# Products in row groups, three slots for four tiles, and one table finished before the other, in a graph network kernel on one core

## The chip, the cores and the metric

One Trainium2 chip, of which the program uses one core. The metric is the device time of one execution in microseconds. It is given as the median of several runs; one further execution was recorded by the hardware profiler, and every row below is from that one.

## The reference, cut to what matters

The inputs are 3,125 nodes with 256 features (`x`), 50,000 edges (`src`, `dst`, sorted by `dst`), 64 attributes per edge and a weight per edge. Two graph layers follow each other. The first gathers `x[src]`, weights it, sums it per `dst`, multiplies by a 256 x 256 matrix, and normalises. The second is the one that matters here:

```python
m_in = jnp.concatenate([h[src], h[dst], edge_attr], axis=1)
m = relu(m_in @ eW1 + eb1) @ eW2 + eb2
agg = jax.ops.segment_sum(m, dst, num_segments=h.shape[0])
h_upd = mlp(jnp.concatenate([h, agg], axis=1), nW1, nb1, nW2, nb2)
return layer_norm(h + h_upd, ln_gamma, ln_beta)
```

Since `eW1` has three blocks of rows, `m_in @ eW1` is `A[src] + B[dst] + edge_attr @ eW1c`, with A = h @ eW1a and B = h @ eW1b computed once per node (512 columns each). The sum over `dst` is taken after the ReLU and before `eW2`.

## The kernel before, in words

Edges are padded to 392 tiles of 128. All data is float32. The program has three stages; the change touches the middle one, in `message_sum(True)`.

**The first layer** ends at about 475 us in the profiled execution. `message_tables` (L252 to L275), on VectorE, makes the first node of each tile's window (`mbase`) and `nwin`, the negative of window start minus partition number, among other tables.

**Heads (A and B).** Loads of the partial tables come in seven parts of 1, 2, 3, 4, 5, 5 and 5 blocks of 128 nodes. VectorE adds them (L1225 to L1227) and makes the statistics; `shift` (L1250) is what ScalarE's `norm` (L1325) waits for. For each of the 25 blocks TensorE transposes h (L1396), ScalarE copies that (L1330), and TensorE makes A and B for the block, two products each over 512 columns (L1406). `ab_ops` (L1039 to L1045) is the order written out by hand: A blocks, with a B block behind every second one, and the remaining B blocks at the end. ScalarE copies each result out of PSUM (L1336) into a ring of six, and SP stores it to DRAM (L1153). VectorE clears `sumT` meanwhile (L1264), 12,800 columns.

**Messages.** Tiles are worked on in quads (four tiles, 98 of them) and octets (four windows of 32 nodes; an octet has 8 tiles in the first 256 tiles, where a window serves two tiles, and 4 tiles in the last 136, where each tile has its own). There are 32 octets in the first part and 34 in the second. For a tile:

- POOL gathers its 128 rows of A from DRAM by `src` (L1208) into one of 22 buffers; four of these share memory with the weights of A and B, and gather t waits until tile t - 22 has been summed.
- SP brings, once a quad, the destinations of the four tiles on 32 partitions (`dst_rows`, L1128), the windows of B (32 rows of 512, L1173: two a quad in the first part, four in the second, each behind a read of its address), and the features of the four tiles on 64 partitions (`features`, L1136).
- ScalarE makes the pick matrix, 32 rows that are one where the window's row is the tile's destination, in two steps: `square` (L1357) and `pick` (L1363), one of each per window.
- TensorE's `prod` (L1421 to L1431) multiplies pick rows, 64 feature rows and a row of ones (97 rows in all) with the window of B, the edge weights and the bias in 97 rows of `rhs`, over 512 columns, into one of six PSUM banks. It waits until the tile five before it has been joined (`PB` is 6).
- VectorE's `join` (L1281) adds the gathered rows of A; ScalarE's `relu` (L1367) follows.
- TensorE's `sums` (L1441) sums the tile over its window with a 128 x 32 selection matrix (`hots`, L1275, on VectorE). Four tiles of four windows go into the four quarters of one bank, side by side. A round has one tile of each window; octets of the first part have two rounds.
- When the octet is done, ScalarE copies the bank (`evac`, L1373), TensorE transposes it (`turns`, L1447), and VectorE adds the four windows into `sumT` (`add`, L1299), one behind each of four joins.

Each engine's order is written out by hand over a step s from 0 to 399. At step s TensorE issues the product of tile s + 5, then the sums due at s, then the transposes due at s. An octet whose last tile is l has its last round at l + 1, its copy at l + 2, its transposes at l + 3 and its adds at l + 3 to l + 6. VectorE at step s joins tile s, then makes the selection matrices of tiles s + 8 to s + 11 when s is a multiple of 4 (in a buffer of 16 tiles, so they wait for the sums of tiles s - 8 to s - 5), then does the adds due.

**The last stage** (L1488 onwards) runs the node MLP and normalisations. It begins when `sumT` is complete.

Of the kernel before, what the change touches and what calls it, by code (L numbers as in the profile page):

```python
# [33 lines left out]
P = 128  # L34
# [16 lines left out]
def build(nc, a, out, n_nodes, n_tiles):  # L51
# [14 lines left out]
    LEAD = 8  # L66
# [29 lines left out]
    start_at = {w[0]: [b] for b, w in enumerate(sum_tiles)}  # L96
# [29 lines left out]
    with ctx:  # L126
# [63 lines left out]
        nwin = sb(ctx, "nwin", [P, n_tiles])  # L190
# [61 lines left out]
        def message_tables(dve, s_tab, first_pass):  # L252
# [9 lines left out]
            if first_pass:  # L262
                step(dve.tensor_copy(mbase[:, :], first_b[:, :]))
# [781 lines left out]
        assert sorted(ab_ops) == sorted([(z, b) for z in "AB" for b in range(NB)])  # L1045
# [40 lines left out]
        def message_sum(first_pass):  # L1086
            st = ExitStack()
            with st:
                tag = "a" if first_pass else "b"
                lhs = sb(st, "lhs_m" + tag, [P, 4 * NQ, P])  # L1090
                rhs = sb(st, "rhs_m" + tag, [P, 8, HID])
                drow = sb(st, "drow_m" + tag, [SW, 4 * ND_Q, P], I32)
# [12 lines left out]
                with nc.Block() as block:  # L1105
                    @block.sync
                    def _(sp):
# [10 lines left out]
                        def edge_weights():  # L1118
                            for g in range(8):
                                sp.dma_start(rhs[SW:SW + EA, g, :], a["eW1"][2 * D:2 * D + EA, :]).then_inc(m_wc, 16)  # L1120
                                sp.dma_start(rhs[SW + EA:SW + EA + 1, g, :], a["eb1"]).then_inc(m_wc, 16)

                        def dst_rows(k):
                            t = 4 * k
                            q = t % (4 * ND_Q)
                            if k >= ND_Q:
                                sp.wait_ge(m_sq, t + 4 - 4 * ND_Q)
                            sp.dma_start(drow[:, q:q + 4, :], a["dst_row"][:, t * P:(t + 4) * P].rearrange("o (j e) -> o j e", e=P)  # L1128
                                         .broadcast_to([SW, 4, P])).then_inc(m_drow[k % ND_Q], 16)

                        def features(k):
                            t = 4 * k
                            q = t % (4 * NQ)
                            if k >= NQ:
                                sp.wait_ge(m_prod, t + 4 - 4 * NQ)
                            sp.dma_start(lhs[SW:SW + EA, q:q + 4, :], a["eaT"][:, t * P:(t + 4) * P].rearrange("f (j e) -> f j e", e=P)  # L1136
                                         ).then_inc(m_ea[k % NQ], 16)

                        if first_pass:
                            for c in range(5):  # L1140
# [23 lines left out]
                        for k in range(QT):  # L1164
# [3 lines left out]
                            for b in sorted(set(sum_of[t:t + 4])):  # L1168
                                at = sp.snap(sp.value_load(mbase_i[0:1, sum_tiles[b][0]:sum_tiles[b][0] + 1],
                                                           min_val=0, max_val=NP - W) * HID)  # L1170
                                if b >= 8:
                                    sp.wait_ge(m_prod, sum_tiles[b - 8][-1] + 1)
                                sp.dma_start(rhs[0:SW, b % 8, :], B_f[bass.ds(at, SW * HID)].rearrange("(n c) -> n c", c=HID)  # L1173
                                             ).then_inc(m_win[b % 8], 16)
# [37 lines left out]
                    def _(dve):  # L1212
# [54 lines left out]
                        dve.memset(lhs[SW + EA:SW + EA + 1, :, :], 1.0).then_inc(m_tab, 1)  # L1267
                        dve.wait_ge(m_tab, 2 if first_pass else MT + 1)
# [456 lines left out]
```

## Time and profile before

| what | us |
|---|---|
| median of 3 runs | 1377.42 |
| lowest and highest | 1374.12, 1382.03 |
| profiled execution, its own time | 1375.27 |
| profiled execution, its span | 1373.4 |
| TensorE busy, share of span | 1141.2, 83% |
| VectorE, ScalarE, POOL busy | 779.0, 672.8, 769.5 |
| mean granted TensorE clock | 0.933 of full |

Busy time on an engine is the union of its instructions as recorded. A float32 product is two records on TensorE, one for each pass over the 512 columns. Ends of TensorE's records are modelled, so starts are the better measure. In a row of the timeline the second number is the time from the start of the first to the end of the last of the instructions merged there, `x8` says how many, and a bracket names idle time before them and what ended it. PE is TensorE, PEld its weight loads, DVE VectorE, ACT ScalarE, SPq the DMA issues of SyncE's queue.

### The profile page before, as it was taken

How to read it: one execution, taken by the hardware profiler on the slowest of the kernel's cores; microseconds unless marked ns; L12 is line 12 of the kernel's file. 1: busy time of each engine (PE TensorE's matmuls, PEld its weight loads, DVE VectorE, ACT ScalarE, POOL GpSimd, SP SyncE). 2: the span in 40 equal slices, each digit the busy share in tenths (PEclk: the TensorE clock that was granted, in tenths of full speed). 3: DMA queues.
4: the chain of work that ended last, by engine and by line, in shares of the span. 5: the costliest groups of instructions: out<-in, count | busy, mean ns of one | idle time of the engine just before them, and what ended most of it. 6: DMA issues, size and time to landing. Idle time of an engine off the chain costs nothing. (4 is left out here: it accounts for less than half of the span.)

```text
span 1373.4 us, 21415 instructions
## 1 busy us (share of the span) xinstructions
PE 1141.2 (83%) x4757; PEld 514.8 (37%) x4757; DVE 779.0 (57%) x2205; ACT 672.8 (49%) x1668; POOL 769.5 (56%) x649
## 2 busy tenths in 40 slices
PE   5477777777889348879999999999999899699996
PEld 4344333333666213333222222222233333255654
DVE  8399889988433075305555555555566566233454
ACT  2356445444233124436776677777787787111011
POOL 0188888888888410063676776777666563213222
PEclk9779889889999769999999999999999999899998
DMA  9778777767887488285888888888998885000000
GB/s 343 246 122 139 123 119 127 115 102 122 123 122 112 68 278 281 111 295 150 255 256 254 254 251 266 265 263 260 272 272 261 242 267 173 26 23 24 25 16 32
DMA packets 134057, 242.15 MB, mean 176 GB/s; under 512 B 23492, under 2 KB 72005, under 8 KB 133148
## 3 DMA queue, kind: packets, MB, share of 16 engines
q0 software_dynamic: 62512, 136.01, 43.0%
q1 hardware_dynamic: 70444, 94.28, 22.6%
q10 hardware_dynamic: 960, 10.35, 1.9%
q8 instruction: 43, 0.70, 0.2%
q14 instruction: 98, 0.80, 0.2%
HBM read 184.00 MB, written 56.56 MB: 175 GB/s over the span
## 5 line engine op out<-in xcount | busy, mean ns | idle before, releaser
L1430 PE MATMUL ps_p_ma<-rhs_ma,lhs_ma 97*128 97x512 f32 x784 | 406.5, 629 | 33.9 <-DVE gatA L1281 17.0
L1208 POOL DMA_INDIRECT gatA<-A_scratch,sci x324 | 309.9, 956 | 202.1 <-PE ps_s_ma L1441 84.1
L830 POOL DMA_INDIRECT table_scratch<-msg_q,idx_q x204 | 333.2, 1633 | 83.9 <-issue 57.8
L1367 ACT ACTIVATE gatA<-gatA 128x512 f32<-128x512 f32 x324 | 200.4, 619 | 118.0 <-DVE gatA L1281 117.8
L1281 DVE TENSOR_TENSOR gatA<-ps_p_ma,gatA 128x512 f32<-128x512 f32 x324 | 214.8, 681 | 62.0 <-PE ps_p_ma L1430 61.6
L1430 PEld LDWEIGHTS ps_p_ma<-rhs_ma,lhs_ma 97*128 97x128 f32 x784 | 122.8, 191 | 273.1 <-issue 186.9
L750 PE MATMUL ps_k_d<-kr_d,lw_d 128*128 128x250 f32 (+3 forms) x376 | 147.7, 510 | 69.3 <-DVE M L608 35.6
L1299 DVE TENSOR_TENSOR M<-ps_s_ma,M 128x128 f32 x264 | 75.3, 285 | 133.5 <-PE ps_s_ma L1447 130.6
L1357 ACT ACTIVATE lhs_ma<-drow_ma,nwin 32x128 f32<-32x128 int32 (+1 forms) x264 | 116.1, 440 | 11.8 <-DMA drow_ma<-in_dst_row 11.7
L750 PEld LDWEIGHTS ps_k_d<-kr_d,lw_d 128*128 128x128 f32 x376 | 70.3, 217 | 123.0 <-ACT lw_d L672 68.8
L686 ACT COPY msg_q<-ps_m_q 128x1024 f32<-128x1024 f32 x51 | 51.6, 1012 | 126.0 <-DMA table_scratch<-msg_q,idx_q 70.7
L1441 PE MATMUL ps_s_ma<-gatA,hot_ma 128*32 128x512 f32 x648 | 101.7, 609 | 3.8 <-ACT gatA L1367 3.8
L1566 ACT ACTIVATE uT<-ps_z,nb 128x512 f32<-128x512 f32 (+1 forms) x28 | 18.0, 641 | 164.2 <-PE ps_z L1537 164.2
L1406 PE MATMUL ps_p_ma<-wab,aggd 128*128 128x512 f32 x200 | 93.3, 611 | 0.0
L1363 ACT ACTIVATE lhs_ma<-lhs_ma 32x128 f32<-32x128 f32 (+1 forms) x264 | 90.8, 344 | 0.4
L1275 DVE TENSOR_TENSOR hot_ma<-iota,relS 128x128 f32<-128x128 f32 x98 | 27.8, 285 | 106.2 <-PE ps_s_ma L1441 106.1
L792 PE MATMUL ps_g_d<-xkd,mt_d 128*128 128x256 f32 x300 | 76.1, 393 | 14.1 <-DVE aggd L617 10.0
L593 DVE TENSOR_SCALAR kr_d<-iotaK,key,w_c 128x250 f32<-128x250 f32 (+3 forms) x188 | 85.0, 474 | 3.2 <-PE ps_k_d L750 3.2
L1653 POOL TENSOR_TENSOR rstd<-vare,half 128x4 f32<-128x4 f32 (+1 forms) x14 | 14.5, 1033 | 125.1 <-DVE vare L1600 125.1
L1208 POOL DMA_INDIRECT wab<-A_scratch,sci x68 | 65.0, 956 | 29.3 <-issue 15.5
L665 ACT ACTIVATE sq_d<-iotaK,nlo 128x128 f32<-128x128 f32 x188 | 74.1, 394 | 0.0
L573 DVE SCALAR_TENSOR_TENSOR junk_q<-srow_q,src_c,tri 128x128 f32<-128x128 int32 x204 | 67.6, 343 | 0.0
(154 smaller groups left out, 1458.7 us busy)
## 6 DMA issues: line engine op xcount, KB each, us to landing
rhs_ma<-B_scratch SPq DMA_DIRECT2D x264, 64.0 KB
srow_q<-in_src_row SPq DMA_DIRECT2D x51, 256.0 KB, 4.1
lhs_ma<-in_eaT SPq DMA_DIRECT2D x98, 128.0 KB
table_scratch<-M ACTq DMA_DIRECT2D x3, 3328.0 KB, 16.0
win_q<-xk_scratch SPq DMA_DIRECT2D x204, 32.0 KB
A_scratch<-wts SPq DMA_DIRECT2D x25, 256.0 KB, 2.1
B_scratch<-wts SPq DMA_DIRECT2D x25, 256.0 KB, 4.1
drow_ma<-in_dst_row SPq DMA_DIRECT2D x98, 64.0 KB
```

Source lines behind the costliest of these rows:

```text
L593: dve.tensor_scalar(kr[:, t % 4, 0:n], iotaK[:, 0:n], key[:, t:t + 1], w_c[:, t:t + 1], ALU.is_equal, ALU.mult).then_inc(d_kr, 1)
L750: pe.matmul(ps_k[:, g % 2, 0:n], lw[:, t % 4, :], kr[:, t % 4, 0:n], start=t == dense_tiles[g][0], stop=t == dense_tiles[g][-1]).then_inc( ...
L792: pe.matmul(ps_g[:, 0:D], mt[:, u % 3, z * P:(z + 1) * P], xkd[:, c, :], start=c == 0, stop=c == KT - 1).then_inc(d_gm, 1)
L830: pool.indirect_dma_start(table[table_of[i]][:, :], bass.IndirectOffsetOnAxis(ap=idx[:, i % (4 * IQ):i % (4 * IQ) + 1], axis=0), msg[:, s, ...
L1208: pool.indirect_dma_start(gat(t), None, A_d[:, :], bass.IndirectOffsetOnAxis(ap=sci[:, t:t + 1], axis=0)).then_inc(m_gat[t % NGAT], 16)
L1281: dve.tensor_tensor(gat(t), ps_p[:, t % PB, :], gat(t), ALU.add).then_inc(m_join, 1)
L1357: act.activation(lhs[0:SW, q:q + n, :], drow[:, d:d + n, :], ACT.Square, bias=nwin[0:SW, t:t + 1]).then_inc(m_sq, n)
L1363: act.activation(lhs[0:SW, q:q + n, :], lhs[0:SW, q:q + n, :], ACT.Relu, bias=1.0, scale=-1.0).then_inc(m_pick, n)
L1367: act.activation(gat(t), gat(t), ACT.Relu).then_inc(m_relu, 1)
L1406: mm = pe.matmul(ps_p[:, i % PB, :], aggd[:, b, c * P:(c + 1) * P], (wa if z == "A" else wb)[:, c, :], start=c == 0, stop=c == 1)
L1430: pe.matmul(ps_p[:, t % PB, :], lhs[0:SW + EA + 1, t % (4 * NQ), :], rhs[0:SW + EA + 1, b % 8, :], start=True, stop=True).then_inc(m_prod, 1)
L1441: pe.matmul(ps_s[j * SW:(j + 1) * SW, o % 2, :], hot[:, t % (4 * NQ), :], gat(t), start=r == 0, stop=r == len(sum_tiles[4 * o]) - 1).then_ ...
```

## The change

- **Three slots for a quad.** `prod` is gone; `quad(k)` issues eight products for four tiles. A tile's product is now two that accumulate in its bank: the features (64 rows) and the picks (32 rows). Features of tiles 0, 1 and 2 of the quad lie on partitions 0 to 63, those of tile 3 on 64 to 127; picks of tiles 0 and 1 on 64 to 95, those of tiles 2 and 3 on 96 to 127. The order is features 0 and 3; features 1, picks 0 and 2; picks 1, features 2, picks 3. The first pair waits for two free banks, the next for two more, for the picks and for the windows.
- **The banks** are given out by a list instead of tile number modulo 6: quad k takes the four that have been free longest, and waits for the join that frees each.
- **TensorE's order.** Quad 0 first, then at step s the sums due, and behind them, when s is a multiple of 4, quad s / 4 + 1; then the transposes. Before, a product preceded the sums at each step.
- **Loads.** Destinations come as two DMAs of 32 partitions by two tiles, features as two (three tiles and one), windows into partitions 64 to 95 and 96 to 127 of `win` (as many as before). The edge weights are two DMAs instead of sixteen, with the bias as a separate one on all partitions.
- **ScalarE.** `square` and `pick` work on 64 partitions, one pick and one or two squares per quad.
- **The bias** is added when B is copied out of PSUM; that copy is now VectorE's (`tensor_tensor` with `ebias`), and the row of ones and its memset are gone. VectorE does it behind the clearing of `sumT`.
- **A ahead of B.** `ab_ops` is all A blocks, then all B blocks. ScalarE normalises block b + 2 before it copies A's block b.
- **Tables.** `nwin` is made for 64 partitions in two instructions, after two of one column each for the partition numbers.

```diff
-    LEAD = 8
@@ tables
-            dve.tensor_scalar(nwin[:, :], mbase[:, :], pid[:, :], -1.0, ALU.add, ALU.mult)
+            for g in (2, 3):
+                rows = slice(g * SW, (g + 1) * SW)
+                dve.tensor_scalar(nwin[rows, :].rearrange("p (k j) -> p k j", j=2),
+                                  mbase[rows, :].rearrange("p (k j) -> p k j", j=4)[:, :, 2 * (g - 2):2 * (g - 2) + 2],
+                                  -1.0, pidn[rows, :], ALU.mult, ALU.add)
@@ order of A and B, banks
-        ab_ops = []
-        for b in range(NB):
-            ab_ops.append(("A", b))
-            if b % 2 and b >= 3:
-                ab_ops.append(("B", (b - 3) // 2))
-        ab_ops += [("B", b) for b in range((NB - 3) // 2, NB)]
+        bank_of, bank_after, free = [0] * n_tiles, [0] * n_tiles, [(j, -1) for j in range(PB)]
+        for t in range(0, n_tiles, 4):
+            for j, (bank, last) in zip((0, 3, 1, 2), free[:4]):
+                bank_of[t + j], bank_after[t + j] = bank, last + 1
+            free = free[4:] + [(bank_of[t + j], t + j) for j in range(4)]
+        ab_ops = [(z, b) for z in "AB" for b in range(NB)]
@@ loads (SP)
-                            sp.dma_start(drow[:, q:q + 4, :], ...broadcast_to([SW, 4, P])).then_inc(m_drow[k % ND_Q], 16)
+                            for g in range(2):
+                                sp.dma_start(drow[(2 + g) * SW:(3 + g) * SW, q:q + 2, :], ...
+                                             .broadcast_to([SW, 2, P])).then_inc(m_drow[k % ND_Q], 16)
-                            sp.dma_start(lhs[SW:SW + EA, q:q + 4, :], a["eaT"][:, t * P:(t + 4) * P]...
+                            sp.dma_start(lhs[0:EA, q:q + 3, :], a["eaT"][:, t * P:(t + 3) * P]...
+                            sp.dma_start(lhs[EA:2 * EA, q, :], a["eaT"][:, (t + 3) * P:(t + 4) * P]).then_inc(m_ea[k % NQ], 16)
@@ VectorE
-                        dve.memset(lhs[SW + EA:SW + EA + 1, :, :], 1.0).then_inc(m_tab, 1)
+                        if first_pass:
+                            for i in range(NB, 2 * NB):
+                                dve.wait_ge(n_ab, i + 1)
+                                ...
+                                dve.tensor_tensor(ring[:, i % NR, :], ps_p[:, i % PB, :], ebias[:, :], ALU.add).then_inc(n_ev, 1)
@@ ScalarE
-                            for i, (z, b) in enumerate(ab_ops):
-                                if z == "A" and b + 1 < NB:
+                            for b in range(NB):
+                                if b + 1 < NB:
                                     transposed(b + 1)
-                                evacuated(i)
-                                if z == "A" and b + 2 < NB:
+                                if b + 2 < NB:
                                     norm(b + 2)
+                                evacuated(b)
@@ TensorE
+                            pe.wait_ge(m_ea[k % NQ], 32 * (k // NQ) + 32)
+                            free(0)
+                            free(3)
+                            feature(0, True)
+                            feature(3, True)
+                            free(1)
+                            free(2)
+                            pe.wait_ge(m_pick, t + 4)
+                            for u in places(k):
+                                pe.wait_ge(m_win[u % 8], 32 * (u // 8) + 32)
+                            feature(1, True)
+                            picked(0, False).then_inc(m_prod, 1)
+                            picked(2, True)
+                            picked(1, False).then_inc(m_prod, 1)
+                            feature(2, False).then_inc(m_prod, 1)
+                            picked(3, False).then_inc(m_prod, 1)
-                        for t in range(PB - 1):
-                            prod(t)
+                        quad(0)
                         for s in range(n_tiles + 8):
-                            if s + PB - 1 < n_tiles:
-                                prod(s + PB - 1)
                             for o, r in sums_at.get(s, []):
                                 sums(o, r)
+                            if s % 4 == 0 and s // 4 + 1 < QT:
+                                quad(s // 4 + 1)
                             for o in turn_at.get(s, []):
                                 turns(o)
```

## Rows read from the trace of the kernel before

**Rows 1.** Timeline of TensorE (start, us, engine, line), end of the heads, first product

```profile
595.51 12.61 PE L1406 MATMUL ps_p_ma<-wab,aggd 128*128 128x512 f32 x29
617.86 14.26 PE L1430 MATMUL ps_p_ma<-rhs_ma,lhs_ma 97*128 97x512 f32 x26 [9.74 <-DMA rhs_ma<-B_scratch]
```

**Rows 2.** Timelines of ScalarE and TensorE, a ReLU and the sums behind it

```profile
1169.28 0.63 ACT L1367 ACTIVATE gatA<-gatA 128x512 f32<-128x512 f32 x1 [2.23 <-DVE gatA L1281]
...
1170.06 1.07 PE L1441 MATMUL ps_s_ma<-gatA,hot_ma 128*32 128x512 f32 x8 [1.91 <-ACT gatA L1367]
```

**Rows 3.** Timeline of TensorE, one cycle of the first part

```profile
699.50 1.06 PE L1441 MATMUL ps_s_ma<-gatA,hot_ma 128*32 128x512 f32 x8
700.49 2.27 PE L1430 MATMUL ps_p_ma<-rhs_ma,lhs_ma 97*128 97x512 f32 x4
702.78 0.65 PE L1447 MATMUL ps_s_ma<-ident,sst_ma 128*128 128x128 f32 x4
...
709.29 1.13 PE L1430 MATMUL ps_p_ma<-rhs_ma,lhs_ma 97*128 97x512 f32 x2
710.35 0.63 PE L1441 MATMUL ps_s_ma<-gatA,hot_ma 128*32 128x512 f32 x3
```

**Rows 4.** Timelines of TensorE, ScalarE and VectorE, one cycle of the second part

```profile
1053.48 0.60 PE L1447 MATMUL ps_s_ma<-ident,sst_ma 128*128 128x128 f32 x4
...
1055.33 1.10 PE L1430 MATMUL ps_p_ma<-rhs_ma,lhs_ma 97*128 97x512 f32 x2 [0.24 <-DVE gatA L1281]
1056.36 1.06 PE L1441 MATMUL ps_s_ma<-gatA,hot_ma 128*32 128x512 f32 x8
...
1059.17 0.60 PE L1447 MATMUL ps_s_ma<-ident,sst_ma 128*128 128x128 f32 x4
...
1054.29 0.29 DVE L1299 TENSOR_TENSOR M<-ps_s_ma,M 128x128 f32 x1 [2.56 <-PE ps_s_ma L1447]
1054.50 0.68 DVE L1281 TENSOR_TENSOR gatA<-ps_p_ma,gatA 128x512 f32<-128x512 f32 x1
...
1055.22 0.63 ACT L1367 ACTIVATE gatA<-gatA 128x512 f32<-128x512 f32 x1 [1.41 <-DVE gatA L1281]
```

**Rows 5.** Timeline of TensorE, the first sums of the message stage

```profile
632.05 1.06 PE L1441 MATMUL ps_s_ma<-gatA,hot_ma 128*32 128x512 f32 x8
```

**Rows 6.** Timeline of POOL, one gather of the second part

```profile
1060.18 0.95 POOL L1208 DMA_INDIRECT gatA<-A_scratch,sci  x1 [0.31 <-issue]
```

**Rows 7.** Timeline of SP's queue, from one quad to the next, second part

```profile
1058.33 0.43 SPq L1128 DMA_DIRECT2D drow_ma<-in_dst_row  x1
...
1063.71 0.58 SPq L1128 DMA_DIRECT2D drow_ma<-in_dst_row  x1
```

**Rows 8.** Stretches: busy of PE, PEld, DVE, ACT, POOL; granted clock, DMA share, GB/s

```profile
1000.00:1050.00 50.00, 46.20 (x171) 17.07 (x171) 29.89 (x78) 40.17 (x114) 33.61 (x36) 1.00 0.97 274
...
480.00:500.00 20.00, 4.76 (x8) 1.78 (x8) 15.15 (x32) 3.03 (x6) 2.14 (x3) 0.50 0.96 303
```

**Rows 9.** Timeline of VectorE, the same cycle of the first part as rows 3

```profile
703.64 0.29 DVE L1299 TENSOR_TENSOR M<-ps_s_ma,M 128x128 f32 x1 [1.46 <-PE ps_s_ma L1447]
...
705.64 0.68 DVE L1281 TENSOR_TENSOR gatA<-ps_p_ma,gatA 128x512 f32<-128x512 f32 x1
...
711.54 0.29 DVE L1275 TENSOR_TENSOR hot_ma<-iota,relS 128x128 f32<-128x128 f32 x1 [3.23 <-PE ps_s_ma L1441]
```

**Rows 10.** Timeline of TensorE, four products on 32 rows each, first layer

```profile
305.09 0.71 PE L771 MATMUL ps_m_q<-win_q,pick_q 32*128 32x256 f32 x8
```

**Rows 11.** Timelines of VectorE and TensorE, the heads

```profile
536.77 0.16 DVE L1250 SCALAR_TENSOR_TENSOR shift_ma<-mv_ma,rstd_ma 128x5 f32<-128x5 f32 x1
...
547.64 10.72 DVE L1264 MEMSET M<- 128x12800 f32 x1 [2.61 <-issue]
...
571.51 0.44 PE L1396 MATMUL ps_s_ma<-ident,M 128*128 128x128 f32 x2 [1.17 <-ACT M L1325]
```

**Rows 12.** Timeline of POOL, the first gather of the message stage

```profile
587.59 1.08 POOL L1208 DMA_INDIRECT gatA<-A_scratch,sci  x1 [42.77 <-DMA A_scratch<-wts]
```

More of the change, by code:

```diff
@@ L1167, in _ @@
                                 dst_rows(k)
[L1168 to L1174, printed above, removed]
+                            for z, u in enumerate(places(k)):
+                                if u >= 8:
+                                    sp.wait_ge(m_prod, 4 * quad_in(u - 8) + 4)
+                                for g in range(2):
+                                    first = sum_tiles[sum_of[t + 2 * g + z]][0]
+                                    at = sp.snap(sp.value_load(mbase_i[0:1, first:first + 1], min_val=0, max_val=NP - W) * HID)
+                                    sp.dma_start(win[(2 + g) * SW:(3 + g) * SW, u % 8, :],
+                                                 B_f[bass.ds(at, SW * HID)].rearrange("(n c) -> n c", c=HID)).then_inc(m_win[u % 8], 16)
                             if k >= NQ:
@@ L1280, in join @@
                             dve.wait_ge(m_gat[t % NGAT], 16 * (t // NGAT) + 16)
[L1281 removed]
+                            dve.tensor_tensor(gat(t), ps_p[:, bank_of[t], :], gat(t), ALU.add).then_inc(m_join, 1)
                         at = {}
@@ L1373, in evac @@
                             act.copy(sst[:, :], ps_s[:, o % 2, :]).then_inc(m_ev, 1)
[L1375 to L1378 removed]
+                        for k in range(2):
+                            square(k)
+                            pick(k)
                         for s in range(n_tiles + 8):
                             if s < n_tiles:
[L1381 to L1382 removed]
+                                ahead = s % 4 == 0 and s // 4 + 2 < QT
+                                if ahead:
+                                    square(s // 4 + 2)
                                 relu(s)
[L1384 to L1385 removed]
+                                if ahead:
+                                    pick(s // 4 + 2)
                             for o in evac_at.get(s, []):
@@ new lines, in _, with quad, free, feature @@
+                        pe.wait_ge(m_tab, 1 if first_pass else MT)
+                        def quad(k):
+                            t, q = 4 * k, 3 * (k % NQ)
+                            def free(j):
+                                if bank_after[t + j]:
+                                    pe.wait_ge(m_join, bank_after[t + j])
+                            def feature(j, start):
+                                rows, col = (slice(EA, P), q) if j == 3 else (slice(0, EA), q + j)
+                                return pe.matmul(ps_p[:, bank_of[t + j], :], lhs[rows, col, :], wea[rows, :], start=start, stop=not start)
+                            def picked(j, start):
+                                rows = slice((2 + j // 2) * SW, (3 + j // 2) * SW)
+                                u = places(k)[j % 2 % len(places(k))]
+                                return pe.matmul(ps_p[:, bank_of[t + j], :], lhs[rows, q + 1 + j % 2, :], win[rows, u % 8, :],
+                                                 start=start, stop=not start)
+                            pe.wait_ge(m_ea[k % NQ], 32 * (k // NQ) + 32)
[14 more added lines that the diff above has]
+                            picked(3, False).then_inc(m_prod, 1)
```

92 lines of the change are left out of this document (43 added, 49 removed).

## The prediction

> **What bounds the kernel now.** The stage the change touches is the message stage, from the first product at 617.9 us to the last sums but one at 1170.1 [rows 1, 2]. TensorE's timeline inside it shows two strictly repeated patterns. In the first 32 octets (8 tiles each) the second round of sums comes at 699.50 and again at 710.35: a cycle of 10.85 us [rows 3]. In the last 34 octets (4 tiles each) the transposes come at 1053.48 and again at 1059.17: 5.69 us [rows 4]. Between 632.05 and 1170.06 lie 538 us [rows 2, 5]; 31 x 10.85 + 33 x 5.69 = 524, and the rest is the last second round and a few stalls. The reader is to see that two more engines come close to this pace. A gather costs POOL 0.95 + 0.31 us [rows 6], 10.1 us for eight tiles. SP, in the last part, goes from one row of destinations at 1058.33 to the next at 1063.71, 5.38 us, hardly resting [rows 7]. The DMA engines are busy 97% of 1000 to 1050 us [rows 8].
>
> The timelines of VectorE and ScalarE then tell why TensorE waits: in both parts there is a ring of waits, and what matters is how many products lie on it, not how many there are. VectorE cannot go past an add (L1299) until the transposes are done, and the next tile's join stands behind that add [rows 4, 9].
>
> **The change, part by part.**
> One product is two records of 0.43 us (29 records in 12.61 us, [rows 1]): 0.86 us; a quad of four has 3.44. The new quad has three slots if disjoint row groups overlap: 2.58 us. That 32-row groups overlap is seen once: eight records of 256 columns took 0.71 us [rows 10], where one such product alone needs about 0.43 (half of 0.86). No row shows a 64-row product beside a 32-row one. Bounds for a slot's price: 0.86 (full overlap) to each product alone, 8 x 0.86 = 6.88 us a quad. I take full overlap, the nearest row being the one of equal groups.
>
> A change of the shape costs something: from the product at 709.29 to the sums at 710.35 are 1.06 us, from the sums at 699.50 to the product at 700.49 are 0.99 [rows 3], so 0.13 to 0.20 over 0.86. I charge 0.20.
>
> *First part, the new ring.* The order on VectorE is unchanged. Transposes to the start of the third join after them (the one that frees slot 2 of the next quad): 702.78 to 705.64, 2.86 [rows 3, 9]. Join start to product start: 1054.50 to 1055.33, 0.83 [rows 4]. Slots 2 and 3: 1.72. To the sums: 0.20. Second round of sums, now straight behind the first: 0.86. From it to the selection matrices on VectorE, which wait for it: 710.35 to 711.54, 1.19 [rows 3, 9]. To the join behind them 0.21 (as an add to a join, 1054.29 to 1054.50, [rows 4]), to slot 2 of the other quad 0.83, slots 2 and 3 1.72, to the transposes 0.20. Sum 10.62 against 10.85: 31 x -0.23 = -7 us. The saved slots are mostly off the ring.
>
> *Second part.* Now the whole quad stands between the sums and the transposes (before, two products did). Transposes to add 0.81, to join 0.21, to its ReLU 0.72 (1054.50 to 1055.22), to the sums 0.78 (1169.28 to 1170.06), to the first slot 0.99, three slots 2.58, to the transposes 0.20 [rows 2, 3, 4]. Sum 6.29 against 5.69: 34 x 0.60 = +20 us. This ring has no branch by which TensorE could run ahead, since the sums wait for the last ReLU and the next quad is queued behind them.
>
> *SP.* Each quad's destinations and features take two DMAs instead of one; an issue takes 0.43 or 0.58 here, so 0.86 to 1.16 more. Windows keep their number and cost. 5.38 + that = 6.24 to 6.54 us a quad in the second part [rows 7]: I take the lower end, since a second issue needs no wait of its own. It is level with the new ring, so 0 us, at worst 34 x 0.25 = +9. In the first part SP has half the windows and waits anyway. Bytes are the same, packets more and smaller; 0.97 x 5.69 = 5.5 us a quad is the DMA's own pace [rows 8], below 6.29: 0 us, and some 5 us if small packets cost a tenth more.
>
> *ScalarE* does half as many squares and picks, on 64 rows at once. On the ring it is only the ReLU: 0 us, while the transposes hold the join back. Without that cover nothing is gained either, since POOL's 10.06 is next.
>
> *A ahead of B.* The total of TensorE's work stays, 50 blocks of four records (1.72 us) and the transposes. Before, B's blocks filled gaps: between A and the next transpose TensorE waited 1.17 us for ScalarE's normalisation [rows 11], which the new order of ScalarE's steps takes away. The last ten blocks of A can start at 536.77, when the shift of their group is there; the group after that comes in time, as its wait is for ScalarE, now earlier. 10 x (1.72 + 0.44 - overlap, say 2.1) from 537.5 gives 558.5, then 25 x 1.72 = 43 gives 601.5 against 608.1: -6.6 [rows 1, 11]. B's copies move to VectorE, about 0.7 us each as a join, beneath 1.72 us of products; VectorE is free at 558.4, when the clearing of 10.7 us ends [rows 11]; were it late, B starts late by that. The gap to the first product was 9.7 us, the last store of B and the first windows [rows 1]; I take 1 less, since 18 gathers, which started at 587.59 and shared the queue, are over by then [rows 12]. The first sums came 14.2 us behind the first product (13 products, 11.2 at full clock); now 8 slots, 6.9, with 3 of slow clock and 1.5 for the seventh tile's ReLU: -2.8 [rows 1, 5]. Together -10, with bounds of -18 (supply of the parts also earlier) and +5 (TensorE, less filled with A alone, stays at the lower clock, as between 480 and 500 us, when the granted clock was 0.50 of full, the 1.2 GHz level, [rows 8]).
>
> *Small things.* The row of ones (a memset) and two windows tables: under 1 us in all, taken as +1. The bias as an operand of B's copy: no time of its own.
>
> **Sum:** -7 + 20 - 10 + 1 = +4 us on the profiled execution's 1375.3. The median of the runs is 1377.4, so the forecast as a median is 1381. Part by part the error is about 10.
>
> **A page against this sum.** The four 32-row products of [rows 10] had one shape; what two shapes do is not in a row. The shape changes of [rows 3] cost 0.13 to 0.20 each, which looks like something being emptied. The Trainium skill, "TensorEngine Tiling (Array Packing)", section Tiling Modes, says that changing the tiling mode, not just the tile, drains TensorE, and it lists 64-row and 32-row tiles as different modes. By that rule no 64-row product runs beside a 32-row one; the second rival is what that would give.
>
> **The rivals.**
> 1. *Full gain.* The rings are looser than I read them, and the time falls to the next pace: POOL's 10.06 per octet, and in the second part SP's 6.24 at worst, POOL's 5.03 at best. -24 and between +19 and -22, with -10: 1320 to 1360, likeliest 1350. For it: TensorE has the most busy time. Against it: the rings reproduce 5.69 (0.81 + 0.21 + 0.83 to the product at 1055.33, 1.03 to the sums at 1056.36, 2.81 for them and two products to the transposes at 1059.17, [rows 4]). Chance 0.13.
> 2. *Shapes exclude each other* (other side). Slots with mixed shapes fall apart: two 64-row products side by side, one, two 32-row ones, one, one, one: six of 0.86 and three changes of 0.20, 5.8 us a quad instead of 2.58. Second ring: +3.2, so 9.5 a quad, 34 x 3.8 = +130. First part: two quads 11.5, sums 1.9, transposes 0.7, and at least 14.1, at most (with the ring's waits) 17: 31 x 3.3 to 6.2 = +100 to +190. Total 1600 to 1700, likeliest 1650. It decides where a 32-row product starts after, not with, the 64-row one. For it: [rows 3]. Against it: that 32-row groups do run together, and disjoint rows need no common wiring. Chance 0.17.
> 3. *Only the passes queue.* If products start strictly in order, the two passes of each one before the next, a product costs 0.43 where it overlaps: 8 x 0.43 + 0.43 = 3.87 a quad. Second ring +1.29: +64; first ring twice +1.3: +73; total about 1505. The eight records of [rows 10] took 0.71, not 8 x 0.21, so equal groups don't queue so; unequal ones might. Chance 0.10. In a sentence of its own: the Trainium skill, "TensorE: Matmul & The Clock Gate", Part 3, says that matmuls start and end in program order; that alone does not give this rival.
> 4. *One change of shape per quad* is paid within overlapping slots (a 32-row group right behind the 64-row one on the same rows), 0.2 each time, twice on the first ring: 31 x 0.4 + 34 x 0.2 = +19: 1400. Chance 0.12.
>
> **How the numbers follow.** A measurement of this kernel tells about 0.5% (7 us) from no change: under 1370.5 is faster, over 1384.3 slower. The forecast's case (1370 to 1392, chance 0.48) gives 0.07 faster, 0.27 same, 0.14 slower. Rival 1 gives 0.13 faster; rivals 2, 3 and 4 give 0.17, 0.10 and 0.12, less 0.02 that the start makes good. Faster 0.20, same 0.29, slower 0.51. The range leaves out rival 2 and the rim of rival 1: 1345 to 1510. The likeliest case's own range is 1370 to 1392.
>
> **What would show it.** Right: sums 10.6 us apart per octet in the first part, 6.3 per quad in the second; joins behind the add behind the transposes; records of a 32-row and a 64-row product starting within 0.05 us of each other; the last B block near 601. Wrong: octets near 10.1 (rival 1) or above 13 (2, 3); the 32-row records start 0.86 or 0.43 after the 64-row ones. The message stage would show the whole of the difference, and the stages before 475 us and after it none.

## The result and the profile after

The changed kernel takes 2037.3 us (median of 4 runs, 2032.9 to 2038.7) against 1377.2 of the kernel before: 1.478 times as long, interval 1.473 to 1.483. The forecast was 1381 and its range ended at 1510. Of the 660 us more, none lies outside the message stage: what follows its last transposes takes 195.1 us (196.6 before), and the heads end 6 us sooner.

Two lines of the page show where and with what. They are 40 slices of the span, each digit the tenths of busy time of TensorE, and of the clock granted to it:

```profile
PE   6577777893889999999999999998888888887997
PEclk9688988996995666666666666666656666668999
```

From slice 13 to slice 36 the clock is 5 or 6 tenths while TensorE is 8 or 9 tenths busy. The same by stretches (busy of PE, PEld, DVE, ACT, POOL; then clock, DMA share, GB/s), to be held beside [rows 8]:

```profile
700.00:900.00 200.00, 188.51 (x431) 54.67 (x430) 54.88 (x123) 61.55 (x114) 62.89 (x66) 0.64 0.41 117
...
1450.00:1800.00 350.00, 302.30 (x721) 92.66 (x714) 88.30 (x228) 102.38 (x205) 93.26 (x98) 0.62 0.38 109
```

TensorE is occupied 94% of the first stretch, with 431 records in 200 us. All other engines and the DMA have fallen to half of their share or less: they wait for it. That already excludes two terms that I had watched, SP's queue and the DMA.

TensorE's timeline through the first part answers to [rows 3]:

```profile
907.10 2.99 PE L1458 MATMUL ps_p_ma<-wea_ma,lhs_ma 64*128 64x512 f32 x6
910.02 1.98 PE L1463 MATMUL ps_p_ma<-win_ma,lhs_ma 32*128 32x512 f32 x6
911.93 1.12 PE L1458 MATMUL ps_p_ma<-wea_ma,lhs_ma 64*128 64x512 f32 x2
912.98 1.12 PE L1463 MATMUL ps_p_ma<-win_ma,lhs_ma 32*128 32x512 f32 x2
914.03 0.66 PE L1497 MATMUL ps_s_ma<-ident,sst_ma 128*128 128x128 f32 x4
915.93 3.79 PE L1458 MATMUL ps_p_ma<-wea_ma,lhs_ma 64*128 64x512 f32 x6 [1.25 <-DVE gatA L1307]
919.65 3.77 PE L1463 MATMUL ps_p_ma<-win_ma,lhs_ma 32*128 32x512 f32 x6
923.36 2.07 PE L1458 MATMUL ps_p_ma<-wea_ma,lhs_ma 64*128 64x512 f32 x2
```

A quad is four rows: three products of 64 rows, three of 32, one of 64, one of 32. Were all shapes to overlap, the 32-row records would start with the 64-row ones. They start behind them. And three products take two slots: 915.93 to 919.65 is 3.72 us for the pair 0 beside 3 and for 1; 919.65 to 923.36 is 3.71 for 0 beside 2 and for 1. The last two stand alone. So equal shapes run side by side, unequal ones exclude each other: six slots, the second rival's list.

The price of a slot changes within these rows. At 911.93 and 912.98 a single product with a change of shape takes 1.05 us to the start of the next; at 923.36 one takes 2.00. The clock does that: in the stretch from 911 to 916 it is granted in full (2.4 GHz), in that from 916 to 925 at half (1.2 GHz):

```profile
911.00:916.00 5.00, 3.75 (x14) 1.27 (x11) 1.10 (x4) 0.18 (x1) 3.82 (x4) 1.00 0.72 208
916.00:925.00 9.00, 9.00 (x14) 2.58 (x14) 3.66 (x8) 5.21 (x10) 0.00 (x0) 0.50 0.35 102
```

The second part, against [rows 4]:

```profile
1501.46 0.66 PE L1497 MATMUL ps_s_ma<-ident,sst_ma 128*128 128x128 f32 x4
1504.02 1.94 PE L1491 MATMUL ps_s_ma<-gatA,hot_ma 128*32 128x512 f32 x8 [1.91 <-ACT gatA L1395]
...
1517.30 1.11 PE L1497 MATMUL ps_s_ma<-ident,sst_ma 128*128 128x128 f32 x4
1520.32 1.93 PE L1491 MATMUL ps_s_ma<-gatA,hot_ma 128*32 128x512 f32 x8 [1.91 <-ACT gatA L1395]
...
1528.78 0.66 PE L1497 MATMUL ps_s_ma<-ident,sst_ma 128*128 128x128 f32 x4
```

Transposes come 15.84 and 11.48 us apart, in turn (5.69 before). In the first part octets take about 23.9 (10.85 before). 31 x 13.0 and 33 x 8.0 give 403 and 264 us: together 667. Counted from the first transposes to the last, the stage takes 1187.3 us for 539.4, so 648 more; the 667 is larger because it leaves out some longer cycles (up to 8.9 us) of the kernel before. The first transposes come 15.5 us later than before (652.84 for 637.38), and 1.5 us are won behind the last: 662 in all, the difference of the two spans.

The heads, against [rows 1]:

```profile
589.74 12.61 PE L1434 MATMUL ps_p_ma<-wab,aggd 128*128 128x512 f32 x29
603.13 1.13 PE L1458 MATMUL ps_p_ma<-wea_ma,lhs_ma 64*128 64x512 f32 x4 [0.78 <-DVE wts L1293]
610.73 2.04 PE L1458 MATMUL ps_p_ma<-wea_ma,lhs_ma 64*128 64x512 f32 x2 [6.47 <-DMA win_ma<-B_scratch]
```

B's products end at 602.35, where I had put them at 601.5. The first pair runs at 603.13, and everything behind it waits for the first windows until 610.73, 8.4 us behind B's end (forecast 8.7). The start was forecast 10 us better, though, and by the first transposes it is 15.5 us worse: the first three quads run at half clock, the second and third in 11.4 us each.

### The profile page after: what moved, and what is told of

It is laid out like the page before. It is cut to its first block and busy times, and to the rows that moved or that the text cites. A ratio compares the mean times of both kernels' runs of the same rounds, so it can differ in the third digit from the quotient of the medians.

```text
span 2035.2 us, 22605 instructions
## 1 busy us (share of the span) xinstructions
PE 1744.8 (86%) x5541; PEld 683.9 (34%) x5541; DVE 796.1 (39%) x2232; ACT 612.0 (30%) x1345; POOL 767.6 (38%) x649
## 3 DMA queue, kind: packets, MB, share of 16 engines
q1 hardware_dynamic: 82636, 93.75, 15.5%
## 5 line engine op out<-in xcount | busy, mean ns | idle before, releaser
L1458 PE MATMUL ps_p_ma<-wea_ma,lhs_ma 64*128 64x512 f32 x784 | 482.9, 983 | 46.6 <-DVE gatA L1307 31.7
L1463 PE MATMUL ps_p_ma<-win_ma,lhs_ma 32*128 32x512 f32 x784 | 440.9, 876 | 0.0
L1458 PEld LDWEIGHTS ps_p_ma<-wea_ma,lhs_ma 64*128 64x128 f32 x784 | 141.9, 284 | 379.7 <-issue 316.5
L1463 PEld LDWEIGHTS ps_p_ma<-win_ma,lhs_ma 32*128 32x128 f32 x784 | 129.1, 249 | 298.3 <-issue 298.3
L1491 PE MATMUL ps_s_ma<-gatA,hot_ma 128*32 128x512 f32 x648 | 176.1, 1058 | 53.4 <-ACT gatA L1395 47.7
L755 PE MATMUL ps_k_d<-kr_d,lw_d 128*128 128x250 f32 (+3 forms) x376 | 152.7, 527 | 66.3 <-DVE M L613 33.6
L1395 ACT ACTIVATE wab<-wab 128x512 f32<-128x512 f32 x68 | 42.1, 628 | 157.4 <-DVE wab L1307 156.8
L1491 PE MATMUL ps_s_ma<-wab,hot_ma 128*32 128x512 f32 x136 | 68.1, 1060 | 11.5 <-ACT gatA L1395 5.7
L1384 ACT ACTIVATE lhs_ma<-drow_ma,nwin 64x256 f32<-64x256 int32 (+1 forms) x132 | 55.5, 444 | 52.7 <-DMA drow_ma<-in_dst_row 50.4
## 6 DMA issues: line engine op xcount, KB each, us to landing
table_scratch<-M ACTq DMA_DIRECT2D x3, 3328.0 KB, 15.7
```

The lines of the kernel that those rows point to most:

```text
L755: pe.matmul(ps_k[:, g % 2, 0:n], lw[:, t % 4, :], kr[:, t % 4, 0:n], start=t == dense_tiles[g][0], stop=t == dense_tiles[g][-1]).then_inc( ...
L1395: act.activation(gat(t), gat(t), ACT.Relu).then_inc(m_relu, 1)
L1458: return pe.matmul(ps_p[:, bank_of[t + j], :], lhs[rows, col, :], wea[rows, :], start=start, stop=not start)
L1463: return pe.matmul(ps_p[:, bank_of[t + j], :], lhs[rows, q + 1 + j % 2, :], win[rows, u % 8, :], start=start, stop=not start)
L1491: pe.matmul(ps_s[j * SW:(j + 1) * SW, o % 2, :], hot[:, t % (4 * NQ), :], gat(t), start=r == 0, stop=r == len(sum_tiles[4 * o]) - 1).then_ ...
```

## The experiments

All times are of one core. e1 to e4 ran beside one run of the kernel before, 1374.6 us; e5 to e12 beside runs of it with a median of 1375.0. All but e8 are single runs, in which a difference of a few us is not read.

### e1: three products of 128 rows in place of the quad's eight

```diff
-feature(0, True); feature(3, True)
+mm(0, 0, True, True)                      # all 128 rows; tile 3's as well while k < 2
...
-feature(1, True); picked(0, False); picked(2, True)
-picked(1, False); feature(2, False); picked(3, False)
+mm(1, 1, True, True)
+mm(2, 2, True, True)
```

> The new kernel's order, waits, loads and other engines, but a quad is three products on all 128 rows, one after another (left out: the fourth tile's product after the first two quads, and the products are not those of the reference). This is the quad that I had counted on: three slots of 0.86 us. If my rings were right and only the slots are not, the stage runs at 10.6 us an octet in the first part and 6.3 a quad in the second, with the granted clock near full, and the whole takes 1370 to 1395 us. If something beside TensorE's products makes the loss (two loads a quad instead of one, ScalarE's paired squares, the order of the sums), most of the 660 us stays: over 1600.

Measured: 1374.4 us. TensorE's timeline in the first part:

```profile
703.23 3.15 PE L1470 MATMUL ps_p_ma<-wea_ma,lhs_ma 128*128 128x512 f32 x6
706.22 0.60 PE L1497 MATMUL ps_s_ma<-ident,sst_ma 128*128 128x128 f32 x4
...
713.55 3.15 PE L1470 MATMUL ps_p_ma<-wea_ma,lhs_ma 128*128 128x512 f32 x6
716.53 0.60 PE L1497 MATMUL ps_s_ma<-ident,sst_ma 128*128 128x128 f32 x4
```

An octet takes 10.31 us (forecast 10.62). In the second part most quads take 6.18 (forecast 6.29), but some take 7.9 or more, and the mean is 6.9. The granted clock is 0.99 from 700 to 900 us and 0.91 from 970 to 1170. So everything in the change but the products themselves (two loads a quad for one, paired squares and picks, the new order of sums, A ahead of B) costs in sum what I had said, and the whole loss lies in what TensorE does with the row groups. It also tells what the change could have brought at best: with three perfect slots, 1374 us, no gain over the kernel before. Between first and last transposes the first part saves 16 us (322.6 for 338.5), the second gives back 28 (220.1 for 191.7), and an earlier start covers the rest (first transposes at 623.65 for 637.38).

### e2, e3, e11: six products of 128, of 64 and of 32 rows

```diff
-return pe.matmul(ps_p[:, bank_of[t + j], :], lhs[0:P, q + c, :], wea[0:P, :], ...)      # e2: 128 rows
+return pe.matmul(ps_p[:, bank_of[t + j], :], lhs[0:EA, q + c, :], wea[0:EA, :], ...)    # e3: 64 rows
+return pe.matmul(ps_p[:, bank_of[t + j], :], lhs[0:SW, q + c, :], wea[0:SW, :], ...)    # e11: 32 rows
```

> As e1, but a quad is six products on all 128 rows, one after another (the sums of the products are not those of the reference): the six slots that the changed kernel shows, without changes of shape between them. Slots alone: 3 x 0.86 = 2.6 us more than e1 for each quad, about 13.3 us an octet in the first part and 8.9 a quad in the second, clock near full, whole about 1540 to 1560 us. If six slots alone made the loss, it would be near 2037. The difference between the two is what the clock and the changes of shape add.

> As e2, but each of the six products uses rows 0 to 63 alone (the sums of the products are not those of the reference). No changes of shape inside a quad. If the clock falls because the products use only part of the rows, the granted clock in the message stage is near that of the changed kernel, 0.62 to 0.66, and the whole takes 1850 to 2000 us. If it falls because of the breaks between shapes, the clock stays near full and the time is that of e2, 1540 to 1560.

> As e2 and e3, but on rows 0 to 31 alone (the sums of the products are not those of the reference). Six single products a quad on 128, 64 and now 32 rows. If fewer rows mean a lower clock, the granted clock is under e3's 0.70 to 0.75, at or near 0.50 through the whole message stage, and octets and quads are those of e3's half-clock stretches, about 24 and 15.4 us: 2040 to 2090 us. If only something about 64 rows mattered, it is e3's 1931 or less.

Measured: 1574.7, 1932.8 and 2119.1 us. The stretch from 700 to 900 us of e2, e3 and e11 in that order:

```profile
700.00:900.00 200.00, 182.28 (x616) 72.84 (x615) 86.97 (x195) 98.43 (x182) 106.21 (x112) 1.00 0.67 195
```

```profile
700.00:900.00 200.00, 186.71 (x452) 66.02 (x452) 67.08 (x150) 75.38 (x140) 78.60 (x82) 0.74 0.51 144
...
1200.00:1700.00 500.00, 438.35 (x832) 155.25 (x831) 120.80 (x308) 139.50 (x280) 129.75 (x136) 0.54 0.36 105
```

```profile
700.00:900.00 200.00, 188.52 (x366) 65.85 (x365) 54.19 (x122) 60.52 (x112) 62.33 (x66) 0.57 0.42 115
```

Same count of products, same waits, no change of shape among a quad's products; only the number of rows differs. The clock goes 1.00, 0.74 (0.54 in the second part), 0.57, although TensorE is 91, 93 and 94% occupied. At full clock e2's octets last 14.3 us and e3's 14.5. e2 came 15 us above its range (1540 to 1560): I had counted 2.6 us more for an octet, and it is 4.0, since slots of both quads lie on the first ring. e3 came inside its lower-clock range, although its clock, 0.74 and 0.54, is not the 0.62 to 0.66 that it was to have; e11 came 30 us above the end of its own, as some octets took 27 us where I had counted 24.

Six slots at full clock, e2 against e1, are worth 200 us.

### e4: 64-row products first, then the 32-row ones

```diff
 feature(1, True)
+feature(2, True)
 picked(0, False)
-picked(2, True)
+picked(2, False)
 picked(1, False)
-feature(2, False)
 picked(3, False)                          # now signals tiles 2 and 3 together
```

> The changed kernel with the order of a quad's eight products changed: the 64-row products first (0 beside 3, then 1, then 2), then the 32-row ones (0 beside 2, 1 beside 3): five slots and one change of shape inside the quad, instead of six slots and four changes. If 64-row and 32-row products exclude each other and equal shapes run side by side, all pairs of 32 rows start together, and at half clock the quad saves a slot of 2.0 us and some 0.6 of changes: 65 x 1.5 to 2.6 = 100 to 170 us less, 1870 to 1940. If the breaks between shapes make the clock fall, it is higher than 0.66 in the message stage, and the time falls further, to 1600. If the eight products run one after another whatever their shapes, nothing is gained: 2037.

Measured: 1748.4 us, below the first range and above the figure for breaks. Its timeline shows the five slots:

```profile
902.68 1.02 PE L1477 MATMUL ps_p_ma<-wea_ma,lhs_ma 64*128 64x512 f32 x2
903.63 1.99 PE L1463 MATMUL ps_p_ma<-win_ma,lhs_ma 32*128 32x512 f32 x8
905.54 0.66 PE L1497 MATMUL ps_s_ma<-ident,sst_ma 128*128 128x128 f32 x4
```

Four 32-row products (8 records) fill 1.91 us: two slots of 0.86 and 0.19 for a change. One slot less and a clock of 0.77 (700 to 900 us; 0.64 in the changed kernel) come together here, so this run alone could not say which of rows and breaks lifts the clock. (The changed kernel has three changes of shape inside a quad, not the four of the expectation.) Order inside a quad is worth 289 us.

### e5 and e6: all rows in use, one shape, and two in turn

```diff
+low(1, 1, True, False); high(2, 1, True, False)   # e5: every slot rows 0-63 beside rows 64-127
...
+full(0, 1, False, True)                           # e6: a 128-row product ahead of each such pair
```

> As e2 and e3, six slots a quad, but each slot is a pair of 64-row products side by side, on rows 0 to 63 and 64 to 127, into different banks (the sums of the products are not those of the reference). The shape is that of e3, the rows in use are those of e2. If the clock fell in e3 because half of the rows stood idle, it is full here (0.95 or more in the message stage) and the time is that of e2, 1575 us, plus up to 30 for changes of shape ahead of and behind each quad. If it fell because of the 64-row shape or its breaks, the clock is that of e3, 0.70 to 0.75, and the time near 1930. If the pairs do not run side by side, the time is over 2000.

> Six slots a quad that all use 128 rows, but of two shapes in turn: one 128-row product, then a pair of 64-row ones, three times (the sums of the products are not those of the reference). Prices the change of shape by itself and asks whether breaks between shapes lower the clock: five changes a quad more than e5. If a change costs 0.13 to 0.20 us and the clock stays full: 65 x 5 x 0.13 to 0.20 = 42 to 65 us above e5. If the breaks pull the clock down (the rival to unused rows): mean clock in the message stage under 0.85, over 1750 us.

Measured: 1672.9 and 1716.3 us. Stretch of e5, then timeline of e6:

```profile
700.00:900.00 200.00, 176.25 (x830) 73.15 (x829) 76.35 (x170) 86.68 (x161) 91.93 (x96) 0.96 0.59 169
```

```profile
905.72 1.12 PE L1476 MATMUL ps_p_ma<-wea_ma,lhs_ma 128*128 128x512 f32 x2
906.77 0.69 PE L1470 MATMUL ps_p_ma<-wea_ma,lhs_ma 64*128 64x512 f32 x1
906.78 0.69 PE L1473 MATMUL ps_p_ma<-wea_ma,lhs_ma 64*128 64x512 f32 x1
...
907.83 1.12 PE L1476 MATMUL ps_p_ma<-wea_ma,lhs_ma 128*128 128x512 f32 x2
```

The two products of a pair (L1470, L1473) start within 0.01 us of each other. With all rows in use the 64-row shape keeps the clock at 0.96 (0.74 in e3), and e6, whose shape changes with every slot, keeps it at 0.98 in the same stretch. So neither the shape nor the breaks lowers it. In e6 each slot starts 1.05 to 1.06 us behind the one before, against 0.86 in one shape: a change costs 0.20, as [rows 3] had it. e5 missed its time, 1575 to 1605, by at least 68 us. Two things stand in its trace: in the first part a wait of 0.62 us for a bank ahead of its second slot (two products had covered that in e2), and in the second part a clock of 0.86, from 1180 to 1400 us. e6's 43 us over e5 are inside its range (42 to 65), but not a clean price of changes; the spacing of its slots is.

### e7: twelve products of 32 rows in three slots of four

```diff
-feature(0, True); feature(3, True)
+feat(0, 0, **first); feat(1, 1, **first); feat(3, 0, **first); pk(2, **first)
+pe.wait_ge(m_slot, 8 * k + 4)
+feat(1, 0, **more); feat(2, 1, **more); pk(0, **more); feat(3, 1, **more)
+pe.wait_ge(m_slot, 8 * k + 8)
+feat(2, 0, **last); feat(0, 1, **last); pk(1, **last); pk(3, **last)
...
-dve.wait_ge(m_prod, t + 1)
+dve.wait_ge(m_prod, t // 4 * 4 + 4)
```

> The changed kernel's sums in equal shapes: each 64-row product split into two of 32 rows, so a quad is twelve products of 32 rows in three slots of four, every slot on all 128 rows and four different banks; a wait for the slot before stands ahead of slots 2 and 3, since products of one tile change their rows from slot to slot. Shapes exclude each other, equal ones run together, unused rows lower the clock: all three predict full clock and 3 x 0.86 us plus two waits of 0.1 to 0.4 a quad, so e1's 1374 + 65 x 0.2 to 0.8 = 1387 to 1430 us. If unequal shapes were not the reason, and groups of rows only seldom overlap: twelve products one after another, over 2000.

Measured: 1650.3 us. A quad in TensorE's timeline:

```profile
906.45 0.70 PE L1473 MATMUL ps_p_ma<-wea_ma,lhs_ma 32*128 32x512 f32 x3 [1.41 <-DVE gatA L1308]
906.47 0.69 PE L1478 MATMUL ps_p_ma<-win_ma,lhs_ma 32*128 32x512 f32 x1
...
909.04 0.70 PE L1473 MATMUL ps_p_ma<-wea_ma,lhs_ma 32*128 32x512 f32 x2 [0.17 <-PE ps_p_ma L1473]
909.05 0.70 PE L1478 MATMUL ps_p_ma<-win_ma,lhs_ma 32*128 32x512 f32 x2
...
910.11 0.66 PE L1515 MATMUL ps_s_ma<-ident,sst_ma 128*128 128x128 f32 x4
...
914.02 1.23 PE L1473 MATMUL ps_p_ma<-wea_ma,lhs_ma 32*128 32x512 f32 x3 [3.26 <-DVE gatA L1308]
```

Four products start within 0.02 us, and twelve take 3.66 us (906.45 to 910.11): equal shapes do run together, four at a time, which settles the exclusion as one of unequal shapes. A slot costs 1.29 here, 0.43 more than bare, for the wait on the slot before. The time missed its range by 220 us, and not by the slots alone: two waits of 0.43 in each of 98 quads are at most 84. The last row shows more, a wait of 3.26 us for VectorE once an octet, and from 700 to 900 us the granted clock is 0.82.

### e12: e1 with e7's two waits

```diff
+free(1); free(2); pe.wait_ge(m_pick, t + 4)       # and the windows', ahead of the first product
 mm(0, 0, True, True)
...
-dve.wait_ge(m_prod, t + 1)
+dve.wait_ge(m_prod, t // 4 * 4 + 4)
```

> e7 took 1650 us where I expected at most 1430, though its four-way slots run together. Besides the slots it had two other waits: its first slot waits for all four banks, pick and windows, and VectorE's joins wait for the whole quad. This kernel is e1 (three products on 128 rows) with those two waits and nothing else. If they explain e7: first ring 13 to 16 us against e1's 10.3 and second 6.4 to 7.3 against 6.2, 1480 to 1570 us. If the four-way slots are the cause, it stays near e1, under 1420. The clock is a second question: all rows are used; if pauses of TensorE lower it as well, it falls here below e1's 0.99, as in e7 (0.82).

Measured: 1509.9 us, inside its range; octets of 14.0 to 15.7 us (10.3 in e1), most quads 6.61. The stretch from 700 to 900 us:

```profile
700.00:900.00 200.00, 135.85 (x437) 50.02 (x439) 86.32 (x193) 95.72 (x178) 103.68 (x109) 0.85 0.66 192
```

The two waits cost 136 us by themselves and, with e7's dearer slots (84), give 1594 of its 1650; what makes the other 56 stays open. All rows are used and the clock is still 0.85, with TensorE 68% occupied. So unused rows are one way to lose the clock and pauses are another.

### e9 and e10: the changed kernel's shapes, with and without unused rows

```diff
-dve.wait_ge(m_prod, t + 1)                        # e10: this edit alone, and in e9 too
+dve.wait_ge(m_prod, t // 4 * 4 + 4)
...
+low(1, 1, True, True); high(2, 1, True, True)     # e9: slot 2 filled, 64 beside 64 rows
+four(1, False); four(2, False)                    # e9: slots 3 and 4, four products of 32 rows each
+low(0, 2, True, True); high(3, 2, True, True)
+four(2, True)
```

> Six slots a quad in the changed kernel's order of shapes (64, 64, 32, 32, 64, 32 rows), but with no row left unused: each 64-row slot is a pair, each 32-row slot four products, into four banks (the sums of the products are not those of the reference); VectorE waits for the whole quad ahead of its first join. Its partner is e10, which differs in the unused rows alone. If unused rows are what lowers the clock: 0.95 or more in the message stage, and the time is e5's 1673 us and three changes of 0.20 a quad, 1680 to 1720. If it is 32-row products or changes of shape: clock and time of e10.

> The changed kernel with one edit: VectorE's joins wait for the whole quad, as in e5 and e9, instead of for their own tile. Products, rows and shapes are those of the changed kernel. The joins start up to three slots later, so the ring is longer: at half clock 1 to 3 us a quad, 65 x 1 to 3 = 65 to 200 us more than 2037. Granted clock as in the changed kernel, 0.6 to 0.7.

Measured: 1702.8 and 2031.3 us. The stretch from 700 to 900 us, e9 and then e10; and e9's second part:

```profile
700.00:900.00 200.00, 176.24 (x1084) 56.58 (x1080) 74.70 (x168) 83.99 (x156) 91.40 (x96) 1.00 0.58 165
```

```profile
700.00:900.00 200.00, 189.77 (x440) 54.09 (x440) 51.18 (x115) 57.22 (x106) 62.44 (x66) 0.64 0.40 113
```

```profile
1270.92 0.66 PE L1511 MATMUL ps_s_ma<-ident,sst_ma 128*128 128x128 f32 x4
1273.48 1.06 PE L1505 MATMUL ps_s_ma<-gatA,hot_ma 128*32 128x512 f32 x8 [1.91 <-ACT gatA L1395]
...
1280.46 0.66 PE L1511 MATMUL ps_s_ma<-ident,sst_ma 128*128 128x128 f32 x4
```

This is the pair that settles the clock. Six slots, the same shapes in the same order, the same waits: with every row at work the clock from 700 to 900 us is 1.00 and the kernel takes 1703 us, inside its range; with half of the rows unused it is 0.64 and 2031 us. From 1180 to 1500 us the two clocks are 0.93 and 0.64: in e9's second part quads of 9.54 us, as shown, alternate with quads of 11.19, in which the clock is below full (0.86 from 1262 to 1274 us). More than twice the products run in 328 us less. The late joins, for which e10 was to pay 65 to 200 us, cost nothing (2031 against 2037): at half clock TensorE is behind everything, and joins stood behind the transposes and their adds anyway. In e9, near full clock, no cost of theirs shows either: from transposes to sums it is 2.56 us, in e1's fast quads 2.51, and the 2.6 us that its octet (16.94) takes over e2's (14.30) are nearly made up by eight more changes of 0.20 and the wait of 0.62 for a bank that e5 shows.

### e8: the first stage alone, on the kernel before

```diff
-        ab_ops = []
-        for b in range(NB):
-            ab_ops.append(("A", b))
-            if b % 2 and b >= 3:
-                ab_ops.append(("B", (b - 3) // 2))
-        ab_ops += [("B", b) for b in range((NB - 3) // 2, NB)]
+        ab_ops = [(z, b) for z in "AB" for b in range(NB)]
...
+                                dve.tensor_copy(ring[:, i % NR, :], ps_p[:, i % PB, :]).then_inc(n_ev, 1)
```

> The kernel before with the change's first stage alone: A's products all ahead of B's, ScalarE's normalisation ahead of A's copies, VectorE copying B; message products, loads and the row of ones as before. I had priced this at -10 us (bounds -18 and +5): 1367 us against 1377. The changed kernel's B end at 602.4 and e1's at about the same speak for -6 in the end of B; if POOL's earlier gathers and the first sums gain nothing, 1371.

Measured: 1366.0 us (expected 1367 to 1371; 12 runs, 1354.7 to 1370.8) against 1375.0 (17 runs): ratio 0.993, interval 0.991 to 0.996. Its profiled run, the shortest of the twelve, against [rows 1, 5]:

```profile
599.81 14.71 PE L1432 MATMUL ps_p_ma<-rhs_ma,lhs_ma 97*128 97x512 f32 x26 [7.07 <-DMA rhs_ma<-B_scratch]
614.45 1.06 PE L1443 MATMUL ps_s_ma<-gatA,hot_ma 128*32 128x512 f32 x8
```

By the medians it is 9 us faster than the kernel before. This profiled run is 20.6 us faster than that of the kernel before, so its first sums, 17.6 us earlier, overstate the gain. It is the only part of the change that a run of its own shows to pay.

## Why the prediction was wrong

**The step that failed** is the price of a slot: "I take full overlap, the nearest row being the one of equal groups." [Rows 10] show groups of one shape, and for one shape it holds (e7: four within 0.02 us). For two shapes it does not: the changed kernel's 32-row records start behind the 64-row ones. A quad has six slots and not three, and its changes of shape cost 0.20 each (e6). With every row at work, and the clock nearly full, that is 1703 us (e9). The second rival had this mechanism, with "six of 0.86 and three changes of 0.20", a second ring of 9.5 us (e9: 9.54 in the quads at full clock), octets of 14.1 to 17 in the first part (e9: 16.9) and 1600 to 1700 us; I gave it 0.17. The Trainium skill's rule that stood behind it ("TensorEngine Tiling (Array Packing)", Tiling Modes: a new mode drains TensorE) agrees with these traces: a product of the other height starts only when the slot before is over, and 0.20 us late. I had weighed it below an argument, that disjoint rows need no common wiring, for which I had no row; on disjoint rows, products of unequal height did not overlap in any of these runs.

**What no case of mine held** is the clock. All of them multiplied slots by 0.86 us (the third by 0.43), prices at full clock. I had seen the half clock in one stretch [rows 8] and used it for the heads alone. The loss splits so: e1 to e9, slots and changes, 328 us; e10 over e9, the clock, 328 us; and from e10 to the changed kernel 6 us, within what single runs tell. The split is an estimate: e9 has late joins, whose cost near full clock was only read from its trace (none seen), and a clock of 0.93 in its second part. Six slots without changes already take 200 of the first 328 (e2). The Trainium skill, "TensorE: Matmul & The Clock Gate", Part 1, has the level set by how busy TensorE has been. Here TensorE was 94% occupied by its records at a mean of 0.64, so the busy share that a profile shows does not decide alone; rows at work count as well (e2, e3, e11; e9 and e10).

**What held**, point by point. Rings: 10.31 and 6.18 us an octet and quad for 10.62 and 6.29, in the undisturbed cycles (e1). Change of shape: 0.20 for 0.20 (e6). SP, DMA and ScalarE at nothing: in e1 the stage keeps its pace with the doubled loads, so they do. A ahead of B: -9 us for -10 (e8), B's end at 602.35 for 601.5. The sum that came of them, 1381, is e1's 1374 but for 7 us, but errors cancel in it: the first part saved 16 us for 7, the second lost 28 for 20 (by the slower quads of 7.9 us and a few longer ones), and the first sums came 13 us earlier (618.8 for 632.05) where I had 10. That the total fits so well is partly luck. So the forecast was right for a kernel whose slots overlap, and this kernel's don't. The third rival (passes queue) falls with e7 for equal shapes and, for unequal ones, with the changed kernel's rows (1.05 us from 911.93 to 912.98, where it has 0.43); the fourth (one change paid within overlapping slots) falls with the same rows, the first (full gain) with e1, whose time is not below that of the kernel before.

**The range** ended at 1510 since it left out the second rival by its chance. That was allowed by the numbers that I had given, but not by the evidence: the one unmeasured behaviour that the whole change rested on should have been held open.

## What to carry to other kernels

Splitting a matrix product into row groups can pay only where the groups that are to run together have the same height: put all of one height together (e4 won 289 us by order alone) and count a slot for each group that stands alone. Before counting on a slot's price at full clock, look at how many of the 128 rows work in each; a split that leaves rows idle can halve the clock of everything else on TensorE, the sums and transposes too. And price the perfect case first: here it was worth nothing, because the ring of waits was made mostly of other things than products.

## What the runs showed of the hardware that was not expected

TensorE's clock falls below full, down to half, with nearly continuous work if the products use few rows: from 700 to 900 us 1.00 with 128 rows, 0.74 with 64, 0.57 with 32, at 91 to 94% occupied (e2, e3, e11), and 0.50 with 32 rows from 1450 to 1800 us; it comes back when the idle rows are filled with other products (0.64 to 1.00, e10 and e9). Pauses lower it also with all rows in use (0.85 at 68% occupied, e12). Whether rows that multiply zeros would hold the clock, and how rows and pauses are weighed against each other, stays open: it was not tried. A wait for the slot before, on TensorE's own count, costs 0.43 us over the bare slot of 0.86 (e7).
